# Softmax denominators of an attention kernel: half sums added on VectorE, four products of 256 columns on TensorE

**Profile.** One profiled execution on the slowest core, in us unless ns is written; L12 is line 12 of the kernel. 1 busy time (PEld: TensorE's weight loads), 2 busy tenths in 40 slices (PEclk: granted clock), 3 DMA queues, 4 the chain that ended last, 5 costly groups with the idle time before them and its releaser, 6 DMA issues.

```text
span 1080.3 us, 19776 instructions
## 1 busy us (share of the span) xinstructions
PE 1019.4 (94%) x6349; PEld 600.1 (56%) x6349; DVE 714.6 (66%) x1295; ACT 596.8 (55%) x945; POOL 711.1 (66%) x510
## 2 busy tenths in 40 slices
PE   4799999999999999999999999999999999987885
PEld 3455555555555555555555555555555554467885
DVE  4766666666767686667666776667666877347764
ACT  5356555566556645665566555665556445545553
POOL 5556655686677657775578558855766577646654
PEclk9699999999999999999999999999999999999998
DMA  5234345443455345434553354444544442265672
GB/s 152 78 95 124 104 141 139 120 142 108 140 170 173 94 122 158 134 116 120 148 158 100 112 161 137 120 120 142 151 126 133 121 120 54 81 200 170 204 208 84
DMA packets 116971, 142.51 MB, mean 132 GB/s; under 512 B 40182, under 2 KB 92154, under 8 KB 116872
## 3 DMA queue, kind: packets, MB, share of 16 engines
q1 hardware_dynamic: 113576, 132.79, 43.1%
q0 software_dynamic: 3296, 8.46, 2.1%
HBM read 44.56 MB, written 63.52 MB: 100 GB/s over the span
## 4 chain that ended last, share of the span: by engine, by line
PE 72%; POOL 8%; issue 5%; ACT 5%; SPq 3%; DMA 3%; DVE 3%; POOLq 0%; DVEq 0%
PE bank L1259 19%; PE st_ps L1242 9%; PE bank L1284 6%; PE bank L1274 5%; PE mx_ps L1219 5%; PE st_ps L1244 5%; PE st_ps L1246 5%; PE st_ps L1248 5%; PE bank L1184 3%; PE bank L1186 2%; POOL rows L606 2%; PE bank L1185 2%; POOL qk L560 2%; PE bank L1210 2%; ACT probs L752 2%
## 5 line engine op out<-in xcount | busy, mean ns | idle before, releaser
L950 DVE TENSOR_REDUCE mxp<-mx_ps 128x2 fp32r<-128x1024 f32 x254 | 310.7, 1223 | 249.5 <-PE mx_ps L1219 248.7
L565 POOL TENSOR_TENSOR psums<-probs 128x1024 f32<-128x1024 f32 x128 | 309.3, 2416 | 193.8 <-PE bank L1274 171.8
L752 ACT ACTIVATE probs<-st_ps 128x1024 f32<-128x1024 f32 x256 | 261.8, 1023 | 283.6 <-PE st_ps L1248 283.5
L1259 PE MATMUL bank<-probs,vals 128*64 128x512 f32 x1024 | 248.4, 606 | 0.0
L560 POOL TENSOR_TENSOR qk<-rope_c,rope_w 128x1024 f32<-128x1024 f32 x64 | 153.0, 2390 | 16.5 <-DMA rope_w<-rope_s 15.1
L1242 PE MATMUL st_ps<-qk_hi,qk_lo 64*128 64x512 f32 x512 | 128.3, 496 | 8.6 <-ACT probs L752 8.5
L1242 PEld LDWEIGHTS st_ps<-qk_hi,qk_lo 64*128 64x128 f32 x512 | 47.9, 183 | 141.1 <-issue 126.8
L1259 PEld LDWEIGHTS bank<-probs,vals 128*64 128x64 f32 x1024 | 62.2, 136 | 112.5 <-issue 108.0
L572 POOL TENSOR_TENSOR onorm<-osb,rden 128x512 f32<-128x512 f32 x63 | 83.2, 1320 | 54.9 <-PE bank L1284 54.9
L1219 PE MATMUL mx_ps<-qk_hi 64*128 64x512 f32 x508 | 104.3, 404 | 9.3 <-ACT qk_hi L740 6.3
L936 DVE TENSOR_TENSOR rope_s<-bank,cs 128x512 f32<-128x512 f32 x126 | 86.4, 685 | 30.4 <-PE bank L1186 27.2
(11 more groups left out here) (192 smaller groups left out, 1466.6 us busy)
## 6 DMA issues: line engine op xcount, KB each, us to landing
rows<-fill SPq DMA_DIRECT2D x271, 194.0 KB, 2.7
rope_w<-rope_s SPq DMA_DIRECT2D x256, 128.0 KB, 2.3
rden<-rden_row SPq DMA_DIRECT2D x126, 128.0 KB, 2.9
vals<-in_w1x SPq DMA_DIRECT2D x39, 259.0 KB, 3.1
rows_in<-rows SPq DMA_DIRECT2D x39, 194.0 KB, 2.9
xraw<-in_x SPq DMA_DIRECT2D x8, 256.0 KB, 3.3
xq<-in_x SPq DMA_DIRECT2D x8, 256.0 KB, 3.3
w2s<-in_w2t SPq DMA_DIRECT2D x8, 256.0 KB, 3.2
```

Source lines behind the costliest of these rows:

```text
L565: g.tensor_tensor(psums[:, half, :, :], probs[:, n % 2, 2 * half, :, :], probs[:, n % 2, 2 * half + 1, :, :], ALU.add).then_inc(pool_sum, 1)
L752: a.activation(probs[:, n % 2, kt, :, :], st_ps[:, :, :], ACT.Exp, scale=SCALE).then_inc(exp_done, 1)
L950: v.tensor_reduce(mxp[:, j % 2, qt, 0:P:DH], ps[:, :, :], AX.X, ALU.max).then_inc(max_read, 1)
L1259: ins = t_.matmul(o_ps[halves(h), :], vals[:, b % 2, kt, c0:c0 + DH], probs[:, n % 2, kt, h, :], start=(kt == 0), stop=(kt == KT - 1))
```

**Timings so far.**

- median of 3 runs: 1080.58 us (1077.81 to 1081.43)
- profiled execution: 1082.07 us, span 1080.3 us
- TensorE busy: 1019.4 us (94%)
- VectorE busy: 714.6 us (66%)
- GpSimd busy: 711.1 us (66%)
- ScalarE busy: 596.8 us (55%)
- mean granted TensorE clock: 0.985

**Reference program.**

```python
dots = jnp.einsum('bhqd,bhkd->bhqk', q, k) * SCALE
attn = jax.nn.softmax(dots, axis=-1)
out = jnp.einsum('bhqk,bhkd->bhqd', attn, v)
...
x = x + _layernorm(attention(_layernorm(x)))
x = x + _layernorm(ffn(_layernorm(x)))
```

**Patch.** VectorE adds the two halves of `psums` into the first (`sum_probs`, after the rope products at kt 0). TensorE then makes four products of 256 columns, one for each head and half of the queries, each into its own 32 partitions; before, it made four of 512 columns, one for each half sum and head. The copy to `den_sb`, the way through DRAM and `den8` are half as large, and `recip` no longer adds two rows.

```diff
-    den_row = nc.dram_tensor("den_row", (4, N), F32, kind="Internal").ap()
+    den_row = nc.dram_tensor("den_row", (4, N // 2), F32, kind="Internal").ap()
...
-                sp.dma_start(den_row, den_sb[0:P:HALF, :]).then_inc(den_out, 16)
+                sp.dma_start(den_row, den_sb[0:P:HALF, 0:N // 2]).then_inc(den_out, 16)
...
-                ge(sp, den_added, m)
-                sp.dma_start(den8[:, :, :], den_row.rearrange("(a h) (p c) -> (h p) a c", a=2, c=8)).then_inc(den8_in, 16)
+                ge(sp, den_recip, m)
+                sp.dma_start(den8[:, :], den_row.rearrange("r (p c) -> (r p) c", c=8)).then_inc(den8_in, 16)
...
-                a.activation(den_sb[:, :], scr1[:, :], ACT.Copy).then_inc(den_copied, 1)
+                a.activation(den_sb[:, 0:N // 2], scr1[:, 0:N // 2], ACT.Copy).then_inc(den_copied, 1)
...
-                v.tensor_reduce(dsum[:, :], den8[:, :, :].rearrange("p a c -> p c a"), AX.X, ALU.add).then_inc(den_added, 1)
-                dve.wait_ge(den_added, m + 1)
-                v.reciprocal(rden8[:, :], dsum[:, :]).then_inc(den_recip, 1)
+                v.reciprocal(rden8[:, :], den8[:, :]).then_inc(den_recip, 1)
+
+            def sum_probs(m):
+                dve.wait_ge(pool_sum, 2 * m + 2)
+                v.tensor_tensor(psums[:, 0, :, :], psums[:, 0, :, :], psums[:, 1, :, :], ALU.add).then_inc(den_sum, 1)
...
                     if kt == 0 and 0 <= n + LEAD < PAIRS:
                         rope_products(n + LEAD, 1)
                         rope_products(n + LEAD, 0)
+                    if kt == 0 and 0 <= n - 1:
+                        sum_probs(n - 1)
...
-                pe.wait_ge(pool_sum, 2 * m + 2)
+                pe.wait_ge(den_sum, m + 1)
...
-                for a in range(2):
-                    for h in range(2):
-                        c0 = (2 * a + h) * HALF
-                        ins = t_.matmul(scr1[c0:c0 + HALF, :], ones[:, 0:HALF], psums[:, a, h, :], start=True, stop=True,
-                                        tile_position=(0, c0))
+                for h in range(2):
+                    for a in range(2):
+                        c0 = (2 * h + a) * HALF
+                        ins = t_.matmul(scr1[c0:c0 + HALF, 0:N // 2], ones[:, 0:HALF], psums[:, 0, h, a * N // 2:(a + 1) * N // 2],
+                                        start=True, stop=True, tile_position=(0, c0))
```

More of the change, by code:

```diff
@@ L199, in sandwich_program @@
         den_sb = at("den_sb", [P, N])
-        den8 = at("den8", [P, 2, 8])
-        dsum = at("dsum", [P, 8])
+        den8 = at("den8", [P, 8])
         rden8 = at("rden8", [P, 8])
@@ L284, in sandwich_program @@
         den8_in = sem("den8_in")
-        den_added = sem("den_added")
+        den_sum = sem("den_sum")
         den_recip = sem("den_recip")
```

**Outcome.** The edit cost 8.3% of the run time.

| | before | after |
|---|---|---|
| median | 1081.01 us (1077.81 to 1081.52) | 1168.18 us (1166.56 to 1172.32) |
| ratio | | 1.0825 [1.08, 1.0851] |
| TensorE busy | 1019.4 us | 1029.7 us (88%) |
| VectorE busy | 714.6 us | 883.6 us (76%) |
| GpSimd busy | 711.1 us | 718.0 us (62%) |

A forecast was written before the change was run, and what follows sets the result against it. The prediction took TensorE to bound the attention loop. Products -26 us, waiting for the addition +2 and statistics pairs +12 gave -12 us, so 1068 us, between 1053 and 1086.

The forecast's parts named there:

- The halved products: TensorE's four denominator products in the attention loop, with half the columns: a gain of 0.42 us per pair, 26 us.
- The addition takes as long as qk_lo: VectorE's new addition of 1024 columns: about 1.19 us, ready at 559.74, TensorE at 559.88; 2 us of waiting in all.
- in most pairs that fits: VectorE's row maximum, reciprocal and qk_lo move back by 1.2 us, with a cost only in the 14 pairs with statistics.
- The pair from which the sum was worked out: The sample pair q 4 of the kernel before, where the denominator products hold TensorE from 559.88 to 560.88.
- The statistics pairs: The 14 pairs q 4 and 5: TensorE waits about 0.85 us for a late row maximum, 12 us in all.
- The way to a slower kernel that the forecast named: VectorE's addition ends 0.6 us behind TensorE, maxima late in ordinary pairs too: 23 us more, about 1104 us; slower 0.18.
- The clock does not change: The clock, like the work outside the attention loop, was forecast to stay as before, with no term in the sum.

**Why the prediction was wrong.**

The main cause of the measured outcome: the change moves VectorE's subtraction of qk_lo (two operands in SBUF), in most pairs, from 1.15 us ahead of GpSimd's next addition of probabilities to 0.21 us behind its start, and there it stands still until GpSimd has finished. The addition puts qk_lo later, and the shorter products release GpSimd sooner. qk_lo took 2.86 us on average instead of 1.29, the row maximum behind it came late, and TensorE waited 67.3 us for the maxima instead of 3.0. With nothing changed but that GpSimd waits for qk_lo, the kernel fell from 1168.2 to 1110.9 us. The forecast was 1068 us, faster than the 1081 us of the kernel before.

- The halved products save about 0.42 us in each of 63 pairs, 26 us. Right: they hold TensorE for 0.57 instead of 1.00 us, and alone (the addition left out, so that half of the keys is missing from the denominators) they bring the kernel to 1052.4 us, ratio 0.9754 [0.9724, 0.9784].
- The addition takes as long as qk_lo, about 1.2 us, and is ready just ahead of TensorE, 2 us of waiting in all; GpSimd has its halves ready earlier. Right in most pairs (median 1215 ns), but in 13 of them it is itself stopped behind a GpSimd operation and takes about 2.2 us, and TensorE waited 14.0 us for it in all. In 8 it waited for GpSimd's halves, 10.3 us in all. Replacing it by a row maximum of the same length with one operand in SBUF, which is never stopped (and leaves half of the keys out of the denominators), gave 1160.4 us against 1168.2, and 1095.6 against 1110.9 where GpSimd also waits for qk_lo.
- The maximum, the reciprocal and qk_lo move back by 1.2 us, and "in most pairs that fits". This is the step that failed. It kept qk_lo at 1.19 us at its new place. Its length depends on what GpSimd does at that moment: 3.26 us when it starts 0.22 us behind GpSimd's addition, 1.17 us when it starts 0.22 us ahead of it. With the addition kept and the products widened again to 512 columns GpSimd is released later, qk_lo comes first, and the kernel took 1110.4 us, 58 us less than the changed kernel with more work on TensorE.
- The pair from which the sum was worked out was not a typical one. In pairs 3 and 4 of a batch GpSimd starts its addition late, behind small norm operations, so there qk_lo stays at 1.17 us after the change as well, in seven of the eight pairs 4 and in four of the pairs 3. In nearly all other pairs GpSimd starts as soon as the products release it.
- The statistics pairs wait 0.85 us each, 12 us in all. They are slower, but not by that step alone. In one pair 4 TensorE waited 0.16 us for its bank, not 0.85. The forecast's own numbers give less too: a maximum that ends at 563.58 and moves back by 1.2 us ends at 564.78, 0.63 us behind the 564.15 at which the bank is wanted, so 9 us in all.
- The way to a slower kernel that the forecast named was the addition ending 0.6 us behind TensorE in every pair, which gave 1104 us. The kernel did become slower, but not by that way: TensorE waited for the addition in 13 pairs only.
- The clock does not change. Wrong, and it seems a consequence: the mean granted clock fell from 0.985 to 0.968. In the three runs in which qk_lo is stopped in some 50 pairs it was 0.961 to 0.968, in the other five 0.980 to 0.988.

One stretch in which the clock fell, in the kernel after: TensorE had waited 1.09 us for a maximum.

```profile
548.52 0.50 PE L1222 MATMUL mx_ps<-qk_hi 64*128 64x512 f32 x2 [1.09 <-DVE mxp L949]
```

The answers for windows of time give its clock, after the busy times of the engines; the first line is the whole loop:

```profile
61.00:1032.00 971.00, 883.43 (x5339) 487.17 (x5335) 764.63 (x935) 489.25 (x689) 608.74 (x369) 0.98 0.40 116
549.60:552.80 3.20, 3.20 (x11) 0.67 (x10) 3.10 (x6) 0.00 (x0) 2.44 (x2) 0.58 0.91 283
```

At 0.58, so mostly at the lower of its two levels (1.2 GHz), the eight products of probabilities with values took 3.21 us instead of 1.94. With GpSimd waiting for qk_lo the mean clock was 0.980, so part of the 57 us that this gave back is the clock's. An estimate: the lower level is half of the upper, so a mean clock of 0.968 over 1165 us is 2 x 0.032 x 1165 = 75 us at the lower level, and 0.980 over 1109 us is 44 us. In the stretch above 1.27 us of 3.2 were lost; at that rate the difference of 31 us is worth about 12 us.

Could it have been read before? Yes, from the trace of the kernel before: qk_lo had a mean of 1294 ns where the median was 1186, and one took 2727, so it was already stopped at times (15 of 64 took over 1.3 us); and ahead of its additions of probabilities GpSimd was idle 171.8 us "<-PE bank L1274", so it starts right when the denominator products end. In an ordinary pair of the kernel before, qk_lo started 0.03 us and GpSimd 1.18 us behind the start of the products (531.42, 531.45 and 532.60). With qk_lo moved back by 1.19 - 0.16 us and the products shorter by 0.42, that makes 1.06 and 0.76: qk_lo would be the second. The Trainium skill, "SBUF — State Buffer", section "Who interferes with whom", says that a VectorE instruction with two SBUF inputs contends with a GpSimd instruction that reads SBUF, that the ports which the two share are an exclusive lock, and that "Issue order, not op shape, decides who blocks." The traces agree in both orders: qk_lo behind GpSimd took 3.26 us and left GpSimd at 2.38; ahead of it, it took 1.17 us and GpSimd's addition 3.20.

The account in us, of the 116 that the added operation costs over the halved products alone: 57 to 65 go with the wait that puts qk_lo ahead of GpSimd, 8 to 15 with the stopped additions, and 43 remain in the pairs with routing, scatter and statistics. With both GpSimd's wait for qk_lo and the row maximum in place of the addition, TensorE waited for VectorE in the pairs with the routing, and for work behind GpSimd in those with the scatter. How much of the 43 is VectorE's list and how much GpSimd's later start stays open.

**What to carry to other kernels.**

An operation that is put ahead of others in an engine's list also changes what they run beside. Before a VectorE operation with two SBUF operands is moved, look in the trace at what GpSimd does at its new place, in every kind of iteration and not in one sample; a mean well above the median, or above the minimum, is a sign that the operation is already being stopped. If two such operations must meet, let the one whose engine has idle time be the second: here one wait on GpSimd was worth 57 us, and having GpSimd come second, by the products of 512 columns (3.20 us instead of 2.38 for its addition), was worth 58. Neither made the change pay: at 1110.9 and 1110.4 us the kernel stayed slower than before it (1078.5 us on the same chip).

**What the runs showed of the hardware.**

A stopped VectorE operation shows as busy, not idle: its record is simply longer. In every run qk_lo and the addition (1024 columns), when stopped, ended 1.08 to 1.09 us after GpSimd's operation, whichever of GpSimd's operations it was. Very small operations are stopped as well, and one operand in SBUF does not always save them: the row maximum with one operand was never stopped (at most 1222 ns), but this cast of one operand was. In the run in which GpSimd waits for qk_lo, a cast of four columns took 2.09 us beside a GpSimd addition, where the same cast in the kernel before took 0.17:

```profile
516.64 2.38 POOL L566 TENSOR_TENSOR psums<-probs 128x1024 f32<-128x1024 f32 x1
...
516.95 2.09 DVE L986 CAST pay<-token 128x4 uint32<-128x4 f32 x1
```
